# Padding the edge rows to 128, and keeping one-hots, lanes, z and gate in other forms and places, in a GNN kernel

**Profile.** One profiled execution on the slowest core, in us unless ns is written; L12 is line 12 of the kernel. 1 busy time (PEld: TensorE's weight loads), 2 busy tenths in 40 slices (PEclk: granted clock), 3 DMA queues, 4 the chain that ended last, 5 costly groups with the idle time before them and its releaser, 6 DMA issues.

```text
span 2420.3 us, 50282 instructions
## 1 busy us (share of the span) xinstructions
PE 1801.7 (74%) x12717; PEld 1218.1 (50%) x12797; DVE 1685.5 (70%) x4031; ACT 1197.0 (49%) x2058; POOL 1789.4 (74%) x1733
## 2 busy tenths in 40 slices
PE   0620888888886999999977777777777777777774
PEld 0620444444443555555555556555656555555553
DVE  8998877778777354212357777777777777777776
ACT  3103888788885101000155555555555555555552
POOL 1787777777777777777777777777777777777773
PEclk7555999999998999999967776777676777777675
DMA  9111101111111111111122222222222222222235
GB/s 279 28 28 55 24 19 25 29 25 28 25 29 38 26 30 29 26 29 28 27 72 63 61 62 64 61 64 61 62 63 61 62 60 63 63 61 63 61 58 35
DMA packets 148914, 124.00 MB, mean 51 GB/s; under 512 B 95712, under 2 KB 133840, under 8 KB 148821
## 3 DMA queue, kind: packets, MB, share of 16 engines
q0 software_dynamic: 55184, 73.72, 12.7%
q1 hardware_dynamic: 90420, 48.47, 7.8%
q10 hardware_dynamic: 3216, 0.82, 0.1%
HBM read 91.51 MB, written 31.37 MB: 51 GB/s over the span
## 4 chain that ended last, share of the span: by engine, by line
PE 29%; POOL 25%; issue 23%; DVE 10%; DVEq 5%; DMA 3%; SPq 2%; ACT 1%; POOLq 0%; ACTq 0%
POOL adj L396 20%; PE ps L1060 8%; PE ps L1094 6%; PE ps L1099 6%; POOL table_e L365 4%; DVEq L228 3%; DVE arena L587 3%; PE ps L1249 2%; SPq L291 2%; DMA adj<-table_q,adj 2%; PE ps L1252 2%; POOL adj L373 1%; PE ps L1140 1%; PE ps L1139 1%; DVE arena L598 1%
## 5 line engine op out<-in xcount | busy, mean ns | idle before, releaser
L396 POOL DMA_INDIRECT adj<-table_q,adj x856 | 870.7, 1017 | 281.4 <-issue 267.8
L365 POOL DMA_INDIRECT table_e<-payload,edge_at x806 | 848.5, 1053 | 304.6 <-issue 245.1
L1060 PE MATMUL ps<-arena 128*128 128x288 bf16 (+1 forms) x1911 | 431.9, 352 | 184.1 <-DVE arena L587 160.0
L1249 PE MATMUL ps<-adj 68*128 68x256 f32 x856 | 395.1, 554 | 203.0 <-issue 125.1
L1060 PEld LDWEIGHTS ps<-arena 128*128 128x128 bf16 x1960 | 209.3, 141 | 376.5 <-DVE arena L587 234.6
L783 DVE TENSOR_TENSOR adj<-ps,adj 128x512 f32<-128x512 f32 x214 | 148.0, 692 | 232.3 <-DMA adj<-table_q,adj 126.1
L1252 PEld LDWEIGHTS ps<-adj 128*128 128x128 bf16 x2568 | 250.3, 126 | 108.9 <-issue 60.0
L1252 PE MATMUL ps<-adj 128*128 x2568 | 296.2, 271 | 0.0
L587 DVE TENSOR_SCALAR arena<-arena 128x800 bf16<-128x800 int16 x588 | 242.6, 443 | 68.2 <-PE ps L1060 41.6
L1249 PEld LDWEIGHTS ps<-adj 68*128 68x128 f32 x856 | 173.0, 251 | 232.1 <-issue 206.3
L1000 ACT ACTIVATE adj<-adj 128x256 f32<-128x256 f32 x214 | 89.1, 416 | 281.5 <-DVE adj L796 281.5
(11 more groups left out here) (228 smaller groups left out, 2784.5 us busy)
## 6 DMA issues: line engine op xcount, KB each, us to landing
table_e<-arena SPq DMA_DIRECT2D x1, 14552.0 KB, 49.5
adj<-table_e SPq DMA_DIRECT2D x214, 68.0 KB
payload<-in_edges SPq DMA_DIRECT2D x62, 221.0 KB, 2.5
adj<-table_q,adj POOLq DMA_INDIRECT x856
table_e<-payload,edge_at POOLq DMA_INDIRECT x806
table_q<-adj SPq DMA_DIRECT2D x6, 256.0 KB, 3.2
arena<-in_x ACTq DMA_DIRECT2D x1, 800.0 KB, 5.8
out_x<-arena SPq DMA_DIRECT2D x1, 448.0 KB
```

Source lines behind the costliest of these rows:

```text
L365: g.indirect_dma_start(out=table_e, out_offset=bass.IndirectOffsetOnAxis(ap=at, axis=0), in_=payload[:, b, c, :], in_offset=None).then_inc ...
L396: g.indirect_dma_start(out=pair_of("gq", k % 2, 512)[:, P * c:P * (c + 1)], out_offset=None, in_=table_q, in_offset=bass.IndirectOffsetOnA ...
L1060: last = mm(adj_acc[b][:, lo:lo + n], low, oh_mv[:, slot, lo:lo + n], start=start, stop=False)
L1249: mm(bank(4 + 3 * b)[:, P * c:P * (c + 2)], pair_of("et", b, 2 * P)[0:2 * PAYLOAD, P * (c // 2):P * (c // 2 + 1)], w_edge, start=True, sto ...
```

**Old kernel.**

| | before |
|---|---|
| median of 3 executions | 2423.44 us (2421.85 to 2423.99) |
| profiled execution | 2423.04 us, span 2420.3 us |
| busy share of the span: TensorE, VectorE, ScalarE, GpSimd | 74%, 70%, 49%, 74% |
| 1300 to 2370 us (edge loop): TensorE, VectorE, ScalarE, GpSimd busy | 799.38, 803.52, 608.86, 812.35 us |
| chain that ended last: TensorE, GpSimd, issue, VectorE | 29%, 25%, 23%, 10% |

**Reference program.**

```python
edge_index = stack([src, dst])
x = x + sage(h, edge_index, edge_attr_16)      # mean over the in-edges, linear maps
x = x + gcn(h, edge_index)                     # sum with degree normalisation
x = x + mean_conv(h, edge_index, weights)      # three rounds of mean, then a linear map
# the last layer, on which most of the change acts
source, target = edge_index
z = concatenate([h[source], h[target], edge_attr_32], -1)
m = sigmoid(z @ W_f + b_f) * softplus(z @ W_s + b_s)
message = segment_sum(m, source)
mean = message.mean(0); var = ((message - mean) ** 2).mean(0)
x = x + h + (message - mean) * rsqrt(var + 1e-5) * gamma + beta
```

**Modification.** Source tiles are padded to 128 rows, so that the edge loop has 208 groups of four spans, each with its own tile number; TensorE reads the four numbers by one load of registers. The one-hots of a group are written by one operation on 16-bit lane numbers held in PSUM, after a small subtraction. z and the gate stay in PSUM, so the products of a group wait for the softplus of the group two before, not for its sum. The split of the message into three bf16 parts is gone: the messages are added up as fp32 products, with one-hots that ScalarE copies to fp32. Two of the additions to the output move from GpSimd to VectorE. In the adjacency stage all 98 windows are written out, the rare further chunks of a window are taken in its middle, the closing products with zeros are gone, and the lane numbers lie in PSUM. In the first stage further number tables lie in PSUM, two long 16-bit operations are cut into pieces, and two loads of edge rows are issued ahead of the fill of the table.

```diff
-RUN = 14
 MOV = TILES * WIN
+PARTS = ((0, 13), (13, TILES))
+TURN = 3
 STILL = 8
 ASIDE = (3, 7)
 PLAIN = STILL - len(ASIDE)
 RING = 6
 BLOCK = 16
 SEEN_BIG = 512.0
-SPAN = 256
-FOURS = -(-((N_EDGES + TILES * (SPAN - 1)) // SPAN) // 2)
-SPANS = 2 * FOURS
+SPAN = 128
+FOURS = -(-((N_EDGES + TILES * (SPAN - 1)) // SPAN) // 4)
+SPANS = 4 * FOURS
+WHOLE = (FOURS - 2) // 4
...
+        oht_out = bank(5, 256).bitcast(bf16)
+        et_out = bank(5)[0:2 * PAYLOAD, 256:512]
+        gates = bank(6, 256)
+        lane = bank(6)[:, 256:512].bitcast(i16).rearrange("p (n c) -> p n c", c=4)
+        keys = M["key"].rearrange("p (b c) -> p b c", b=2)
+        oh4 = M["oh"].rearrange("p (s n c) -> p s n c", s=4, c=4)
...
-            return [eng.value_load(M["tile_of"][0:1, ds(i * 8 + (2 * k + h), 1)], min_val=0, max_val=TILES - 1)
-                    for h in range(2)]
+            _, tiles = nc.values_load_multi_w_load_instructions(M["tile_of"][0:1, ds(i * 16 + 4 * k, 4)], engines=(mybir.EngineType.PE,),
+                                                                min_val=0, max_val=TILES - 1,
+                                                                skip_runtime_bounds_check_because="a span's tile is a count of 1 to TILES tiles less one")
+            return tiles
...
+            for b in range(2):
+                sp.dma_start(payload[:, b, :, :], edges[:, BATCH * b:BATCH * (b + 1), :]).then_inc(s_e32[b], 16)
...
-            spans = table_e[0:TABLE, :].rearrange("(s r c) w -> r s (c w)", r=P, c=2)
+            spans = table_e[0:TABLE, :].rearrange("(s r) w -> r s w", r=P)
 
             def load(i, k):
                 sp.wait_ge(s_tr, i * 4 + (k + 1))
                 sp.wait_ge(s_add, i * 4 + (k + 1))
-                sp.dma_start(pay(k).bitcast(i32).rearrange("p (s w) -> p s w", s=2),
-                             spans[:, ds(i * 8 + 2 * k, 2), :]).then_inc(s_pay[k], 16)
+                sp.dma_start(pay(k).bitcast(i32).rearrange("p (s w) -> p s w", s=4),
+                             spans[:, ds(i * 16 + 4 * k, 4), :]).then_inc(s_pay[k], 16)
...
-            gather(FOURS // 4, 0)
-            gather(FOURS // 4, 1)
-            g.tensor_tensor(xs, xs, hs, ALU.add).then_inc(s_rest, 1)
-            pool.wait_ge(s_rest, 1)
-            g.tensor_tensor(xs, xs, vecs[:, 2:3, :].broadcast_to([P, TILES, FEAT]), ALU.add).then_inc(s_rest, 1)
+            for k in range(FOURS % 4):
+                gather(FOURS // 4, k)
...
+            for to, table in ((ps[:, 1024:2048], S["number"]), (bank(6)[:, 160:160 + PAIRS // 2], S["pair_no"][:, 0:PAIRS // 2 * 2]),
+                              (bank(6)[:, 384:512], S["edge_no"])):
+                link(dve.tensor_scalar(to.bitcast(i32), table.bitcast(i32), 0, None, ALU.logical_shift_right))
...
             def low_rows(b, w):
                 v.wait_ge(s_now, w + 1)
-                dve.tensor_tensor(oh_lo[:, b, :, :], iota_at,
+                dve.tensor_tensor(oh_lo[:, b, :, :], lane_no,
                                   key_now[:, b, :].unsqueeze(1).broadcast_to([P, P, STILL]),
                                   ALU.is_equal).then_inc(s_lo, 1)
 
...
-                                         B["less"][:, ds(w, 1)], iota_at[:, :, 0:2], ALU.add, ALU.is_equal)
+                                         B["less"][:, ds(w, 1)], lane_no[:, :, 0:2], ALU.add, ALU.is_equal)
 
...
             plain = [c for c in range(STILL) if c not in ASIDE]
-            with v.Fori(0, WINDOWS // RUN) as i:
-                first, count, before = window_trip(v, i * RUN)
-                nearby(0, i * RUN, first)
-                low_rows(0, i * RUN)
...
+            first, count, before = window_trip(v, 0)
+            nearby(0, 0, first)
+            low_rows(0, 0)
+            for w in range(WINDOWS):
+                b, more = w % 2, w + 1 < WINDOWS
+                for k, c in enumerate(plain):
+                    if k == TURN:
+                        with v.Fori(0, count) as j:
+                            late_low(w, first, before, j)
+                            for a in range(2):
+                                late_row(first, j, a)
+                    still_row(w, first, c, k)
+                    if more:
+                        if k == 0:
+                            first_next = trip_value(v, w + 1, 0)
+                        elif k == TURN:
+                            nearby(1 - b, w + 1, first_next)
+                            count_next = trip_value(v, w + 1, 1)
+                            before_next = trip_value(v, w + 1, 2)
+                if more:
+                    v.wait_ge(s_free, w * 2 + 2)
+                    low_rows(1 - b, w + 1)
+                    first, count, before = first_next, count_next, before_next
...
                 v.wait_ge(s_sc, i * 4 + (k + 1))
-                big = [P, 2, P]
-                for h in range(2):
-                    last = dve.scalar_tensor_tensor(
-                        M["oh"][:, 512 * (k % 4) + 256 * h:512 * (k % 4) + 256 * (h + 1)].rearrange("p (c n) -> p c n", c=2),
-                        M["lane"].unsqueeze(1).broadcast_to(big), M["tile_at"][:, ds(i * 8 + (2 * k + h), 1)],
-                        pay_of(k % 4).bitcast(i32)[:, 2 * h:2 * h + 2, EDGE_F:EDGE_F + 1].broadcast_to(big),
-                        ALU.add, ALU.is_equal)
-                last.then_inc(s_oh3, 1)
+                b = k % 2
+                dve.tensor_tensor(keys[:, b, :], pay_of(k % 4).bitcast(i32)[:, :, EDGE_F],
+                                  M["tile_at"][:, ds(i * 16 + 4 * k, 4)], ALU.subtract).then_inc(s_key, 1)
+                v.wait_ge(s_key, i * 4 + (k + 1))
+                dve.tensor_tensor(oh4[:, k % 4, :, :], lane, keys[:, b, :].unsqueeze(1).broadcast_to([P, P, 4]),
+                                  ALU.is_equal).then_inc(s_oh3, 1)
 
             def add_rows(i, k):
 
                 b = k % 2
                 v.wait_ge(s_z, i * 4 + (k + 1))
                 v.wait_ge(s_g[b], (i * 2 + k // 2) * 64 + 64)
-                dve.tensor_tensor(pair_of("z", b, 512), bank(4 + 3 * b), pair_of("gq", b, 512),
+                dve.tensor_tensor(bank(4 + 3 * b), bank(4 + 3 * b), pair_of("gq", b, 512),
                                   ALU.add).then_inc(s_add, 1)
...
-                z3, ln3 = by_chunk("z", b, P), by_chunk("ln", b, P)
+                z3, ln3 = bank(4 + 3 * b).rearrange("p (c w) -> p c w", w=P), by_chunk("ln", b, P)
...
-                hm, m1, m2, m3 = M["hm"], *(pair_of(m, b, 256) for m in ("m1", "m2", "m3"))
                 v.wait_ge(s_gt, i * 4 + (k + 1))
-                dve.tensor_tensor(hm, pair_of("gate", b, 256), pair_of("val", b, 256), ALU.mult).then_inc(s_hm, 1)
                 v.wait_ge(s_sc, i * 4 + (k + 3))
-                v.wait_ge(s_hm, i * 4 + (k + 1))
-                dve.tensor_copy(m1, hm).then_inc(s_m1, 1)
-                v.wait_ge(s_m1, i * 4 + (k + 1))
-                dve.tensor_tensor(hm, hm, m1, ALU.subtract).then_inc(s_r1, 1)
-                v.wait_ge(s_r1, i * 4 + (k + 1))
-                dve.tensor_copy(m2, hm).then_inc(s_m2, 1)
-                v.wait_ge(s_m2, i * 4 + (k + 1))
-                dve.tensor_tensor(m3, hm, m2, ALU.subtract).then_inc(s_m3, 1)
+                dve.tensor_tensor(pair_of("hm", b, 256), gates, pair_of("val", b, 256), ALU.mult).then_inc(s_hm, 1)
...
-                z, ab = pair_of("z", b, 512), pair_of("ab", b, 512)
+                z, ab = bank(4 + 3 * b), pair_of("ab", b, 512)
...
-                g = pair_of("gate", k % 2, 256)
                 act.wait_ge(s_ga, i * 4 + (k + 1))
-                a.activation(g, g, ACT.Exp).then_inc(s_gt, 1)
+                act.wait_ge(s_hm, i * 4 + (k + 1))
+                a.activation(gates, pair_of("gate", k % 2, 256), ACT.Exp).then_inc(s_gt, 1)
+
+            def widened(i, k):
+
+                act.wait_ge(s_oh3, i * 4 + (k + 1))
+                act.wait_ge(s_sc, i * 4 + (k + 3))
+                a.copy(pair_of("wide", k % 2, 512).rearrange("p (c n) -> p c n", c=4), oh4[:, k % 4, :, :].rearrange("p n c -> p c n")).then_inc(s_wide, 1)
...
-            with pe.Fori(0, WINDOWS // RUN) as i:
-                count, before = trip_value(pe, i * RUN, 1), trip_value(pe, i * RUN, 2)
...
-                    for lo in range(0, MOV, 512):
-                        last = mm(adj_acc[b][:, lo:lo + 1], zeros[:, :], zeros[:, 0:1], start=False, stop=True)
-                    last.then_inc(s_win, 1)
...
+            count, before = trip_value(pe, 0, 1), trip_value(pe, 0, 2)
+            for w in range(WINDOWS):
+                b, k = w % 2, 0
+                pe.wait_ge(s_adj, w + 1)
+                pe.wait_ge(s_lo, w + 1)
+                for c in range(STILL):
+                    if c == TURN:
+                        with pe.Fori(0, count) as j:
+                            for a in range(2):
+                                pe.wait_ge(s_late, (before + j) * 2 + (a + 1))
```

(150 more changed lines are left out.)

68 lines of the change are left out of this document (20 added, 48 removed).

**After the run.** New time over old: 0.9476, so faster.

The kernel after takes 2296.84 us (median; 2293.68 to 2297.53) against 2423.32 us of the kernel before on the same chip: a ratio of 0.9476, 95% interval 0.946 to 0.9493, 126.5 us less. The forecast was 2318 us, with a range of 2268 to 2375 us.

What follows compares the result with a forecast made beforehand. The prediction took GpSimd to bound the edge loop. Fewer groups (32 us), shorter gathers (50 us) and the part before the loop (22 us) summed to 104 us less, so about 2318 us, range 2268 to 2375 us.

Steps and rivals of the forecast that it cites:

- GpSimd bounds the loop, other engines have slack: Edge loop: GpSimd's 856 gathers with their gaps take 1152.1 us and set the pace; TensorE, VectorE and ScalarE have slack.
- the products leave TensorE about even: Edge loop: four fp32 products in place of twelve were to leave TensorE's load about even.
- The strongest case for slower: Edge loop: TensorE, VectorE, ScalarE in series at 5.9 us a group, loop 1227 us, time about 2476 us; slower 0.07.
- Six groups fewer, 32 us: Edge loop: 214 groups cut to 208, six times 5.38 us, saves 32 us.
- A gather gets shorter, 50 us: Edge loop: a group of four gathers falls from 5.38 to 5.14 us, over 208 groups 50 us more.
- The cause given for it, VectorE's casts: Edge loop: a gather takes 0.95 us undisturbed, 1.20 us where VectorE runs its casts, which go away.
- Ahead of the loop 22 us: Before the edge loop: written-out windows, two early loads and fewer collisions of the moves together counted as 22 us.
- the written-out windows: Window loop before the edge loop: removing VectorE's idle 4.76 us at each of six inner turns, worth up to 28 us.
- the moves cap the gain: Before the edge loop: GpSimd's moves end at 1231 us with the layers, so gain holds only as far as they speed up.

**Why the prediction was right, and where its steps were wrong.**

The main cause of the 126.5 us is GpSimd's rate of indirect DMAs in the edge loop: 24 gathers of target rows fewer, and 0.944 instead of 1.017 us for each of the 832 that stay. The loop went from 1148.3 to 1054.6 us by this. After the change the kernel hangs on GpSimd from its first move of edge rows into the table, at 57 us, to the last gather at 2262 us, but for a wait of 22 us at 139 us. The other 28 us lie ahead of the loop, where two things had to come together: sooner moves and written-out windows. The forecast of 104 us less had the path right and two of its three terms too small; it came near although it gave the wrong main reason for slow gathers, which is luck in part: it counted with the gather that nothing disturbs, whatever the disturbance was.

- **GpSimd bounds the loop, other engines have slack.** Right. After the change it is 61% of the chain with 31% issue, and nearly every gap before a gather is the 0.30 us of issue. The copy that ScalarE got (0.644 us), z's longer stay in PSUM and the fp32 products cost nothing that the time shows. That the products leave TensorE about even was wrong: they take 279.0 us for 148.2, and TensorE is busy for 4.50 us of a group's 5.07 in place of 4.00 of 5.37; the slack covers it. The strongest case for slower, 5.9 us a group by TensorE, VectorE and ScalarE in series, did not come about.
- **Six groups fewer, 32 us.** Right: 24 gathers at 1.346 us.
- **A gather gets shorter, 50 us.** It was 63 us: (1.346 - 1.270) times 832. The forecast kept a pitch of 1.285 us, 0.035 us over the undisturbed 1.25, for loop turns and late landings. That allowance was too large: what exceeds the 0.305 us of issue is 18 us in all, at 10 of the gathers, or 0.022 us a gather. No collision stayed: from the 5th to the 99th percentile a gather now takes 0.940 to 0.949 us.
- **The cause given for it, VectorE's casts.** Wrong in the main. The 1.20 us gather that the prediction read (at 1803.73 us of the kernel before) starts not under a cast but behind one, which began at 1803.35 us and took 0.29 us. It starts 0.06 us into the subtraction that follows, a row of the same timeline that the prediction left out:

```profile
1803.67 0.43 DVE L809 TENSOR_TENSOR adj<-adj 128x256 f32<-128x256 f32 x1
```

  What holds a gather up is a VectorE operation that reads from SBUF alone, runs when the gather starts and has over some 0.13 us still to run; the gather then ends later by about the time beyond that 0.13 us. Gathers that started under operations on two SBUF tensors took 1.05 to 1.13 us in the kernel before, those under the sum with one operand in PSUM 0.951 us, as with VectorE idle. With z, gate and lanes put back in SBUF a gather rose to 0.979 us and the time by 25.6 us; with the split of the message beside that, to 0.997 us and by 39.8 us. Two unread subtractions a group added 0.017 us a gather, two unread casts 0.008 us: with 0.20 to 0.25 us still to run, either made a gather 1.036 us long, but a cast takes 0.28 us and a subtraction 0.42. Over all 856 gathers of the kernel before, the time above 0.951 us sums to 56 us: 25.4 us under the softplus operations and the product with the gate, 18.1 under the split's two subtractions, 11.0 under the one-hots, 1.9 under the casts. So the forecast was right that the split and the one-hots held gathers up, wrong that it was the casts, and it left out the largest share, which z and the gate in PSUM removed. The rows of one gather had to be read with the operation under its start. The Trainium skill (SBUF — State Buffer, Who interferes with whom) states that a VectorE instruction with two SBUF inputs contends with a GpSimd instruction that reads SBUF; these runs agree, a gather reading its row numbers from SBUF. The same section of the Trainium skill has casts among the operations that can take the shared ports; with two unread casts more a group the trace agrees, 0.981 against 0.944 us for the gathers under the second.
- **Ahead of the loop 22 us.** It was 28.3 us, by a step mis-sized and one that held. Mis-sized: the written-out windows were put at up to 28 us, from the 4.76 us of idle VectorE at each inner turn. With the windows in turns again the window stage took 520 us instead of 422 us, and the kernel 30.3 us longer. The forecast counted the steps between the 7 passes of 14 windows only, which measured 22 us; 78 us more, 0.86 us a window, lie inside the passes. Held: the moves cap the gain. 70 of the 99 us by which the windows end sooner are idle time after the change: the layers are done at 1134 us, the moves at 1203 us, and VectorE waits 70.60 us for them.
- **The moves.** Behind the first 65 moves, the other 741 and 50 gathers between them run from 172.9 to 1231.3 us before and from 160.9 to 1202.9 us after: 12.0 us of earlier start and 16.4 us of rate, good to some 8 us, as in other traces of the same code they end at 1194.7 to 1197.8 us. With the number tables ahead of the loop back in SBUF a move went from 1.009 to 1.038 us, and the kernel took 11.9 us more; the slow moves are those that start under operations which again read SBUF alone, as in the loop.

Open: 0.020 of the 0.073 us a gather, some 17 us, which the runs did not bring back. By the sums above the old one-hots hold 0.013 of it; the other 0.007 us are in gathers that nothing disturbs (0.951 us before, 0.944 after), and no run shows why. Open too is what in the passes costs a window 0.86 us.

**What to carry to other kernels.**

Where GpSimd's indirect DMAs pace a kernel, look at what VectorE reads while one is issued: operands in PSUM in place of SBUF shortened each by 0.035 us here, with VectorE no faster for it. What counts is how long such an operation still runs when the DMA starts, so a short one harms less than a long one. Read such a collision from the operation under the start of the slow instruction, over many of them; the neighbour in the timeline misled here. And where two engines end a stage together, price both: a gain on one counts only up to the other, and both had to move for the 28 us.

**What the runs showed of the hardware.**

- A gather that starts clear of such operations is steady to some 0.01 us (0.940 to 0.949 us after), and the operation needs to run at its start: with z, gate and lanes back in SBUF, 194 gathers that met the same softplus operations later on took 0.946 us on average.
- A cast within SBUF and an operation on two SBUF tensors delay a gather alike. Over the five traces that have such operations (about 0.3 to 0.5 us long), the added time was what the operation still had to run less 0.13 us on average, where it had more than 0.15 us to run and had not just begun. A gather that started under 0.03 us into one was almost never slowed (0.944 us for 36 under the unread subtractions), and one with an operand in PSUM cost nothing (0.943 us for 146 gathers under the one-hots).
- Ahead of the loop, operations on one SBUF tensor do it too: after the change 173 moves under the chunk rows (128x800, int16 to bf16, against a number a partition) took 1.047 us, against 0.958 us at the median.
- A loop paced so evenly locks its phases: with z, gate and lanes back in SBUF, 180 of the 832 gathers started under the one-hots, but only 18 under the two softplus operations, though these read SBUF twice as well. What an operand in SBUF costs thus depends on where in GpSimd's 1.3 us from gather to gather its operation falls.
- Inside a hardware loop over 14 windows a window took 5.15 us on average, the same operations written out 4.29 us, with the number of instructions of the data path unchanged (1960 products in either).
